# Four edits in the third and fourth layer of a one-core stack: split statistics, ScalarE's order, row stores by batch, batch additions behind the last slot

### What is the reference?

```python
x = x + L0(_gn(x))      # local correlations and a 1x1 convolution
x = x + L1(_gn(x))      # attention of 32 heads of 8 channels, softmax over the batch
x = x + L2(_gn(x))      # gram layer, below
x = x + L3(_gn(x))      # mixture of experts, below

def _gn(v, G=32, eps=1e-05):
    g = v.reshape(B_, G, C_ // G, H_, W_)
    m = jnp.mean(g, axis=(2, 3, 4), keepdims=True)
    s = jnp.var(g, axis=(2, 3, 4), keepdims=True)
    return ((g - m) / jnp.sqrt(s + eps)).reshape(v.shape)

def L2(x):
    xf = x.reshape(b, c, h * w)
    convx = jnp.einsum('oc,bcn->bon', W, xf)
    xxT = jnp.einsum('bcn,bdn->bcd', xf, xf)
    return gamma[0] * jnp.einsum('bcd,bdn->bcn', xxT, convx) + xf

def L3(x):              # tokens of 256 channels, 8 experts, the best 2 for each token
    probs = softmax(x @ gate_w.T)
    rw, sel = top_k(probs, 2)
    combine = one_hot(sel, 8) weighted by rw / sum(rw)
    for e in range(8):
        h = gelu(x @ w1[e].T) * (x @ w3[e].T)
        out = out + combine[:, e:e + 1] * (h @ w2[e].T)
    return out
```

### What was edited?

1. Statistics of layer 2, first chunk: the first 224 positions of each batch get their bn_stats before the last group's first half is added, into a buffer of their own; the last 32 positions get theirs after it. TensorE sums both with the group matrix scaled by 224/256 and 32/256 (two small ScalarE copies at the start make these). The second chunk's statistics move behind the first chunk's normalisation, and TensorE's sum of them into the batch loop. TensorE's filling matmuls (keep_busy) are laid out anew.
2. ScalarE: for batch 1 the turned copy of batch 2 and the lower block stand ahead of the deviation; for batch 3 the normalisation of layer 3's chunk 0 stands behind the copy of the gram block; for batch 7 the row copy stands ahead of the lower block; turned_rows(1) stands ahead of the deviation of layer 3's second half.
3. Token rows are stored as batches 0-1, 2, 3, then 4-5 and 6-7. VectorE makes the early plan before it adds batch 7 and finds the early experts after the statistics of layer 3's second half. TensorE turns slot 0 before the group sum of that half, with filling matmuls between.
4. In the last slots VectorE only sums the planes of batches 0, 1 and 2 (one a step); all turns on TensorE and all additions come behind the last slot. SyncE issues the stores of batches 0 and 1, not 0 to 4, ahead of the last loads.

```diff
--- before.py
+++ after.py
@@ -50,7 +50,8 @@
     SPLIT = 12
     FIRST_SLOTS = (TOP * SPLIT * P + E * (P - 1)) // P
     FIRST_BATCHES = SPLIT * P // N
-    DONE_BATCHES = 5
+    BEFORE_LAST = N - N // NG
+    DONE_BATCHES = 2
     NONE = 64.0
     YROWS = T + P
     YR = 4
@@ -118,6 +119,8 @@
         slot_e = sb("slot_e", [P, SLOTS + 1], mybir.dt.int32)
         SPC = H * BPC
         stats = sb("stats", [P, NCH, SPC, 6])
+        stats_first = sb("stats_first", [P, 1, SPC, 6])
+        group_parts = sb("group_parts", [P, 2, P])
         gn = sb("gn", [P, NCH, 4, SPC])
         gn_tmp = sb("gn_tmp", [P, NCH, SPC])
         m_bf = sb("m_bf", [P, 2, P], bf16)
@@ -295,7 +298,7 @@
 
             return slice((q % 2) * TILES + (q // 2) * HALF, (q % 2) * TILES + (q // 2 + 1) * HALF)
 
-        sums_at = {37: (0,), 38: (1, 2), 39: (3,), 40: (4,), 41: (5,)}
+        sums_at = {37: (0,), 38: (1,), 39: (2,)}
 
         def batches_at(s):
 
@@ -385,11 +388,11 @@
                     sp.dma_start(*weights[(g - 1) * HPG + i]).then_inc(w_in, 16)
             assert (NG - 2) * HPG == len(weights)
 
-            def store_rows(c):
-
-                sp.wait_ge(row_done, BPC * (c + 1))
-                sp.dma_start(row_dram[c * CH:(c + 1) * CH, 0:C].rearrange("(t p) c -> p t c", p=P),
-                             rows[:, c * TPC:(c + 1) * TPC]).then_inc(row_out[c // 2], 16)
+            def store_rows(b, n=BPC):
+
+                sp.wait_ge(row_done, b + n)
+                sp.dma_start(row_dram[b * N:(b + n) * N, 0:C].rearrange("(t p) c -> p t c", p=P),
+                             rows[:, H * b:H * (b + n)]).then_inc(row_out[b // (B // 2)], 16)
 
             def store_gates(half):
 
@@ -404,10 +407,11 @@
                              x_res[:, :, b * N:(b + 1) * N]).then_inc(out_done, 16)
 
             store_rows(0)
+            store_rows(2, 1)
             store_gates(0)
-            store_rows(1)
-            store_rows(2)
-            store_rows(3)
+            store_rows(3, 1)
+            store_rows(4)
+            store_rows(6)
             store_gates(1)
             for i in range(YR):
                 sp.wait_ge(y_out[i], 16 * ((FIRST_SLOTS - i + YR - 1) // YR))
@@ -472,7 +476,7 @@
                                              ).then_inc(y_out[k % YR], 16)
 
             pool.wait_ge(plan_done, 1)
-            pool.wait_ge(row_out[0], 16 * 3)
+            pool.wait_ge(row_out[0], 16 * 4)
             for k in range(EARLY):
                 gather(k)
             for q in range(4):
@@ -530,6 +534,8 @@
             nc.scalar.preload_act_table_set("natural_log_exp_and_others")
             act.wait_ge(first_in, 16 * FIRST)
             nc.scalar.activation(ident_neg[:], ident[:], ACT.Copy, scale=-1.0)
+            nc.scalar.activation(group_parts[:, 0], group_sb[:], ACT.Copy, scale=BEFORE_LAST / N)
+            nc.scalar.activation(group_parts[:, 1], group_sb[:], ACT.Copy, scale=1 - BEFORE_LAST / N)
 
             def squares_of(c):
                 act.wait_ge(xhat_act, BPC * (c + 1))
@@ -672,11 +678,17 @@
                 act.wait_ge(xx_turned, a + 1)
                 nc.scalar.activation(xxt[:, a % 2, 3], ps[:, 2, 3 * P:4 * P], ACT.Copy).then_inc(xx_low, 1)
 
-            for b in range(B):
+            def turned_x(b):
+
                 act.wait_ge(tr2_done, b + 1)
                 nc.scalar.activation(xt[:, b % 2], bank(b % 2), ACT.Copy).then_inc(xt_done, 1)
+
+            for b in range(B):
+                if b != 2:
+                    turned_x(b)
                 if b == 3 or b == 5:
                     deviation(3, (b - 3) // 2)
+                if b == 5:
                     normalise(3, (b - 3) // 2)
                 if b == 7:
                     act.wait_ge(cx_done, b + 1)
@@ -686,19 +698,23 @@
                 if b >= 2:
                     act.wait_ge(o_done, b - 1)
                 nc.scalar.activation(xxt[:, b % 2, 0:3], ps[:, 2, 0:3 * P].rearrange("p (k c) -> p k c", k=3), ACT.Copy).then_inc(xx_out, 1)
+                if b == 1:
+                    turned_x(b + 1)
+                    lower_block(b)
                 if b + 1 < NCH:
                     deviation(2, b + 1)
-                    lower_block(b)
+                    if b != 1:
+                        lower_block(b)
                     normalise(2, b + 1)
-                if b == B - 1:
-                    lower_block(b)
+                if b == 3:
+                    normalise(3, 0)
                 if b == 6:
                     act.wait_ge(shifted, 1)
...
                 if b >= B // 2:
                     row_copy(b - B // 2)
-                if NCH - 1 <= b < B - 1:
+                if NCH - 1 <= b:
                     lower_block(b)
             def turned_rows(s, r):
                 act.wait_ge(xtr_done, s + 1)
@@ -739,8 +755,8 @@
                                      ).then_inc(hi_placed, 1)
 
             turned_rows(0, 0)
+            turned_rows(1, 1)
             deviation(3, 2, 2)
-            turned_rows(1, 1)
             normalise(3, 2)
             normalise(3, 3)
             nc.scalar.preload_act_table(ACT.Gelu)
@@ -806,6 +822,16 @@
                 link(nc.vector.tensor_tensor(square, mean, mean, ALU.mult))
                 nc.vector.scalar_tensor_tensor(out=square, in0=scaled, scalar=2.0 / N, in1=square, op0=ALU.mult,
                                                op1=ALU.add).then_inc(gn_sums[k], 1)
+
+            def statistics_of(buf, first, width):
+
+                for h in range(H):
+                    for i in range(BPC):
+                        count(nc.vector.bn_stats(buf[:, 0, h * BPC + i], x_res[:, h, i * N + first:i * N + first + width]))
+                dve.wait_ge(dve_chain, chain[0])
+                square, mean, scaled = (view(buf, i, [[6, SPC], [3, 2]]) for i in range(3))
+                link(nc.vector.tensor_tensor(square, mean, mean, ALU.mult))
+                return nc.vector.scalar_tensor_tensor(out=square, in0=scaled, scalar=2.0 / width, in1=square, op0=ALU.mult, op1=ALU.add)
 
             def variance(k, c, n=1):
 
@@ -994,14 +1020,17 @@
             attention_steps(dve, attention_step)
             normalise_last(UNITS - 2, BQ // 2)
             normalise_last(UNITS - 1, 0)
+            dve.wait_ge(x2_added, NG - 1)
+            count(statistics_of(stats_first, 0, BEFORE_LAST))
             add_last(0)
 
             dve.wait_ge(x2_added, NG)
-            statistics(2, 0)
-            statistics(2, 1)
+            statistics_of(stats, BEFORE_LAST, N - BEFORE_LAST).then_inc(gn_sums[2], 1)
+            add_last(1)
             variance(2, 0)
             second_half(2, 0)
-            add_last(1)
+            dve.wait_ge(x2_added, NG + 1)
+            statistics(2, 1)
             dve.wait_ge(x2_added, NG + 1)
             def choose(half):
 
@@ -1260,6 +1289,8 @@
                 if b == 7:
                     for step in range(7):
                         early_slots(step)
+                if b == B:
+                    early_plan()
                 if b >= 1:
                     dve.wait_ge(o_done, b)
                     dve.wait_ge(xsum_done, b)
@@ -1280,11 +1311,10 @@
                 if b == 7:
                     for top in range(TOP):
                         place_in_slot(0, top)
-            early_plan()
-            early_experts()
             dve.wait_ge(x3_done, B)
             statistics(3, 2)
             statistics(3, 3)
+            early_experts()
             variance(3, 2, 2)
             coefficients(3, 2, 2)
             normalised_half(2)
@@ -1385,8 +1415,6 @@
                     expert_rows(s - 3, r - 3)
                 for b in batches_at(s):
                     sum_planes(b)
-                for b in batches_at(s - 1):
-                    add_batch(b)
 
             def sum_planes(b):
 
@@ -1402,14 +1430,15 @@
                                         ).then_inc(x4_done, 1)
 
             slot_steps(dve, slot_step)
-            added, summed = (sum(len(batches_at(s)) for s in range(SLOTS + 2 + i)) for i in range(2))
-            for b in range(added, summed):
+            summed = sum(len(batches) for batches in sums_at.values())
+            for b in range(FIRST_BATCHES):
                 add_batch(b)
-            for b in range(summed, B + 1):
-                if b < B:
-                    sum_planes(b)
-                if b > summed:
-                    add_batch(b - 1)
+                if b + summed < FIRST_BATCHES:
+                    sum_planes(b + summed)
+            for b in range(FIRST_BATCHES, B):
+                sum_planes(b)
+            for b in range(FIRST_BATCHES, B):
+                add_batch(b)
 
         @block.tensor
         def _(pe):
@@ -1420,9 +1449,11 @@
                     pe.wait_ge(gn_var, gn_calls(k, c) - 1)
                 if k == 1:
                     pe.wait_ge(n2_floor, NCH)
-                for i in range(2):
```

(26 more changed lines are left out.)

### What did one profiled run look like?

The page is one execution under the profiler, slowest core; times in us unless marked ns, Lnnn a source line. Parts: engine busy times, 40 slices in busy tenths (PEclk is TensorE's granted clock), DMA queues, the critical chain, the costliest instruction groups (busy, mean ns, idle before and its releaser), DMA issues.

```text
span 617.3 us, 13005 instructions
## 1 busy us (share of the span) xinstructions
PE 563.7 (91%) x4594; PEld 353.2 (57%) x4595; DVE 479.9 (78%) x872; ACT 324.5 (53%) x701; POOL 388.2 (63%) x243
## 2 busy tenths in 40 slices
PE   3998798999999999999999999898998999999992
PEld 1553456656555555655556555476985655656661
DVE  5557776799999999999999999878485863333364
ACT  2623584567676766767677676534323533333320
POOL 2200383799999999999999999633005267766531
PEclk9997796699999999999999999999998999999996
DMA  7130166232432332332333320000012223322376
GB/s 218 37 105 1 54 202 264 87 101 71 109 100 73 110 97 79 105 103 80 97 106 78 97 58 2 2 0 1 28 44 80 70 80 103 99 87 87 96 248 211
DMA packets 34272, 56.62 MB, mean 92 GB/s; under 512 B 8525, under 2 KB 21478, under 8 KB 34086
## 3 DMA queue, kind: packets, MB, share of 16 engines
q1 hardware_dynamic: 29750, 44.74, 24.0%
q0 software_dynamic: 3744, 10.39, 5.3%
q10 hardware_dynamic: 720, 0.72, 0.4%
HBM read 38.43 MB, written 17.40 MB: 90 GB/s over the span
## 4 chain that ended last, share of the span: by engine, by line
PE 34%; DVE 30%; issue 27%; DMA 5%; ACT 3%; POOL 1%; SPq 0%; ACTq 0%; POOLq 0%; DVEq 0%
DVE m_bf L957 14%; PE ps L1756 11%; PE ps L1777 5%; DVE x_hat L964 5%; PE ps L1553 2%; PE ps L1461 2%; DVE stats L803 2%; DMA k_stack<-qk_parts 1%; PE ps L1745 1%; PE ps L1766 1%; PE ps L1690 1%; PE ps L1450 1%; PE ps L1562 1%; PE ps L1637 1%; PE ps L1477 1%
## 5 line engine op out<-in xcount | busy, mean ns | idle before, releaser
L446 POOL TENSOR_TENSOR e_ring<-e_ring,x_hat 128x1024 f32<-128x1024 f32 (+1 forms) x127 | 269.8, 2127 | 33.6 <-ACT x_hat L631 21.8
L621 ACT ACTIVATE e_ring<-ps 128x1024 f32<-128x1024 f32 x128 | 131.2, 1025 | 92.6 <-PE ps L1562 92.6
L957 DVE TENSOR_REDUCE m_bf<-ps 128x128 bf16<-128x1024 f32 x128 | 154.7, 1209 | 6.1 <-PE ps L1553 6.1
L964 DVE TENSOR_REDUCE x_hat<-e_ring 128x128 f32<-128x1024 f32 x128 | 154.2, 1204 | 3.9 <-ACT e_ring L621 3.9
L1553 PE MATMUL ps<-q_stack,k_stack 72*128 72x128 bf16 x1024 | 139.6, 320 | 1.2 <-DMA k_stack<-qk_parts 1.2
L1553 PEld LDWEIGHTS ps<-q_stack,k_stack 72*128 72x128 bf16 x1024 | 104.2, 133 | 28.6 <-issue 26.4
L1562 PE MATMUL ps<-m_bf,ident_neg 128*128 128x512 bf16 x256 | 81.2, 400 | 13.7 <-DVE m_bf L957 6.2
L1581 PE MATMUL ps<-e_ring,v_slot 128*32 128x128 f32 x2048 | 86.0, 285 | 1.1 <-POOL e_ring L446 0.6
L1581 PEld LDWEIGHTS ps<-e_ring,v_slot 128*32 128x32 f32 x2048 | 50.1, 109 | 56.5 <-issue 53.0
L1756 PE MATMUL ps<-w_sb,e_ring 128*128 x156 | 75.5, 609 | 1.9 <-ACT e_ring L707 1.0
L464 POOL DMA_INDIRECT e_ring<-token_rows,slot_x x39 | 37.7, 967 | 49.6 <-DMA token_rows<-work 35.3
(11 more groups left out here) (215 smaller groups left out, 672.2 us busy)
## 6 DMA issues: line engine op xcount, KB each, us to landing
q_stack<-qk_parts SPq DMA_DIRECT2D x32, 288.0 KB
k_stack<-qk_parts SPq DMA_DIRECT2D x32, 288.0 KB
w_sb<-in_w13T_dram SPq DMA_DIRECT2D x16, 256.0 KB, 7.4
qk_parts<-e_ring SPq DMA_DIRECT2D x8, 384.0 KB, 3.2
qk_parts<-scratch SPq DMA_DIRECT2D x2, 1536.0 KB, 19.8
x_res<-in_x_dram SPq DMA_DIRECT2D x8, 256.0 KB, 3.9
w_sb<-in_w2T_dram SPq DMA_DIRECT2D x8, 256.0 KB, 7.4
token_rows<-work SPq DMA_DIRECT2D x4, 512.0 KB, 3.1
```

Source lines behind the costliest of these rows:

```text
L446: nc.gpsimd.tensor_tensor(ev, ev, view(x_hat, CH + (u % RS) * P, [[0, quads], [1, P], [0, 2]]), ALU.mult).then_inc(norm_done, 1)
L621: nc.scalar.activation(e_ring[:, u % ER, :], score_banks(v), ACT.Exp).then_inc(exp_done, 1)
L957: nc.vector.tensor_reduce(m_bf[:, u % 2], by_position(score_banks(v).rearrange("p a c -> p (a c)")), AXY, ALU.max).then_inc(max_done, 1)
L964: nc.vector.tensor_reduce(s_sum[:, u % 2], by_position(e_ring[:, u % ER, :]), AXY, ALU.add).then_inc(sum_done, 1)
```

### How fast was the old version?

| | |
|---|---|
| median of 3 runs | 620.45 us (616.24 to 620.98) |
| profiled execution, its own time | 619.12 us |
| its span | 617.3 us |
| TensorE matmul busy | 563.7 us, 91% |
| VectorE busy | 479.9 us, 78% |
| ScalarE busy | 324.5 us, 53% |
| GpSimd busy | 388.2 us, 63% |
| mean granted clock of TensorE | 0.958 |
| chain that ended last | TensorE 34%, VectorE 30%, issue 27%, DMA 5%, ScalarE 3%, GpSimd 1% |

### Did it help?

Change in run time: -0.52%.

| | before | after |
|---|---|---|
| median of 20 runs | 617.44 us (612.94 to 621.72) | 615.03 us (609.62 to 617.54) |
| ratio, with its 95% interval | | 0.9948 [0.9924, 0.9973] |
| profiled execution, its own time | 619.12 us | 610.68 us |
| its span | 617.3 us | 608.8 us |

What follows compares the result with a forecast made beforehand. The prediction took the kernel as a chain through TensorE, its ScalarE copies and short DMA and GpSimd waits. Terms 1.4 + 2.3 + 1.1 + 0.5 + 0.6 = 5.9 us off 620.45 gave 614.6, with overlap 615.0 us, range 611.5 to 619.0.

Steps and rivals of the forecast that it cites:

- ScalarE's order: Gram layer: TensorE's waits of 0.48, 1.10 and 1.16 us for ScalarE copies go; 2.7 us less 0.4 for VectorE, 2.3 counted.
- Split statistics: Start of the gram layer: bn_stats over 32 positions take about 0.5 us instead of 1.40; VectorE 1.6 us earlier, 1.4 counted.
- Rows stored by batch: Token rows before the first gather: the store's last piece is half as large and its copy earlier, 1.1 us counted.
- The clock at the first experts: First two experts' eight matmuls, 5.39 us at reduced clock: new filling may lift it, 1.9 us at even odds, 0.5 counted.
- The end: Last scatters: the last starts 1.1 us earlier without turns and additions between slots; four stores may cost half, 0.6 counted.

### Why the time came out as forecast while most of its terms did not

The forecast was 615.0 us and the median is 615.03 us, but that is partly luck: it took 5.4 us off the 620.45 us of three runs, while 20 runs put the kernel before at 617.44 us and the change takes off some 3.2 us. The base was 3 us too high and the gain over 2 us too large.

The main cause of the measured gain is the gram layer, which is 1.95 us shorter from attention's last products to its own last one (62.96 to 61.01 us in the two traces; a second trace of the kernel before has 62.98 us, and three more with the changed gram layer have 61.00 to 61.03 us); the end adds 0.5 to 1.0 us. Put back one at a time, ScalarE's order costs 1.32 us there, the split statistics 0.64 us, and the end 0.5 to 1.0 us. What the rows stored by batch win, the first experts give back.

**Split statistics: 1.4 us counted.** The first normalised x comes 1.40 us earlier, exactly as counted. But with the old statistics put back into the changed kernel the gram layer ends only 0.64 us later. The step that failed is the thought that the second chunk's statistics, moved off the first path, cost nothing where they go. TensorE's sum of them moved into the batch loop, behind batch 0's products of x with itself, and the second chunk's normalised x comes 6.78 us behind the first instead of 6.02 us; with the old statistics put back it is 6.02 us again. The chain of the kernel after (the chain that ended last: start, duration, what) runs through these products (line 1748), the sum (line 1455) and the coefficients to the second chunk's normalised x:

```profile
402.84 1.31 PE ps L1748 x8
404.14 0.36 PE ps L1455 x4
404.53 0.17 DVE gn L841
...
406.58 0.73 DVE x_hat L861 x2
```

The moved statistics also meet GpSimd. In the kernel after an operation of 8 elements a partition with two inputs takes 1.11 us at 401.88 us and ends at 402.99, just as GpSimd's addition of 400.47 plus 2.49 us ends at 402.96; the same line takes 0.17 us where GpSimd is idle. The Trainium skill, page "SBUF — State Buffer", section "Summary: rules for kernel authors", says that if VectorE has two SBUF inputs while a GpSimd operation reads SBUF, the second one to issue "fully blocks" until the first finishes; with this rule the trace agrees. The meeting costs nothing here: the statistics are done at 403.20 us, and TensorE takes up their sum at 403.98 us without having waited for them.

**ScalarE's order: 2.3 us counted.** It is worth 1.3 us. The forecast added up TensorE's waits of 0.48, 1.10 and 1.16 us. With the old order put back into the changed kernel the same three waits return, 2.74 us in all, and the layer is 1.32 us longer; beside the old statistics the order is worth 1.31 us. VectorE's copy of batch 3 starts 21.60 us behind the first normalised x with or without the first two waits, so these two were slack behind VectorE, and only the third, where a copy stood behind ScalarE's normalisation, was on the path. The chain of the kernel before says the same. From 411.8 to 430 us it holds no piece of TensorE's, only VectorE's work and short pieces of ScalarE's (0.21 us each); three of its pieces:

```profile
420.94 0.60 DVE e_ring L1254
421.54 0.67 DVE x_res L1267
422.23 1.42 DVE stats L803 x4
```

The forecast named VectorE as the next limit and took off 0.4 us for it. This is the step that failed: VectorE was the limit already, and it kept 1.4 us of the 2.74 and not 0.4.

**Rows stored by batch: 1.1 us counted.** The first gather comes 1.85 us earlier behind the gram layer (1.44 instead of 3.29 us), more than counted, and the first experts' matmuls only 0.12 us earlier (8.40 instead of 8.52). What releases it now is VectorE's early plan and no longer the landing of the rows, so the earlier plan has its part in this. The forecast read the first gather's start as the path and did not follow the other thing that TensorE waits for there. The change also puts the finding of the experts' numbers behind 3.4 us of statistics, and TensorE stood 2.53 us waiting for them. With just these five operations put ahead of the statistics again, TensorE waits 0.60 us for the gathered rows, and the first experts start 7.32 us behind the gram layer, 1.08 us earlier than in the kernel after and 1.20 us earlier than before, near the 1.1 counted. That kernel takes 610.40 us, 0.9922 [0.9891, 0.9953] of before; the interval holds the changed kernel's 0.9948, so it is the stage that shows the gain and not the whole time. This step failed, and its cause is shown. TensorE's new order has a part in it: with its old order and fillings put back, and the experts' numbers as late as in the changed kernel, the first experts start 7.84 us behind the gram layer.

**The clock at the first experts: 0.5 us counted, at even odds of 1.9.** The eight matmuls took 5.39 us in both traces of the kernel before, at a granted clock of 0.50 (1.2 GHz) for most of them, and 3.60 us in the kernel after, at 1.00. But the half-clock stretch did not go, it moved: in the kernel after it lies at 470 to 474 us, on the transposes of the token rows and the next expert:

```profile
470.00:472.00 2.00, 2.00 (x14) 1.93 (x14) 1.64 (x8) 1.34 (x3) 0.00 (x0) 0.66 0.02 8
472.00:474.00 2.00, 2.00 (x10) 1.91 (x9) 1.34 (x7) 1.34 (x4) 0.00 (x0) 0.50 0.62 209
```

(answer by stretches, kernel after; the third number from the end is the granted clock.) From the last product of the gram layer to the late plan it takes 28.63 us in both traces of before. With the new start of the experts it takes 27.56 and 27.55 us in two traces, and 29.34 and 29.22 us in two others, where TensorE's clock fell a first time right behind the 2.5 us of waiting as well. So this stage, which holds the rows' term as well, wins 1.1 us or loses 0.6 to 0.7, and over these four it is a gain of 0.2 us; four traces don't say how often it is which. The gain doesn't need the new fillings: in the one trace with the old order and fillings put back the eight matmuls took 3.70 us and the stage 27.43 us.

**The end: 0.6 us counted.** It is 0.5 to 1.0 us. The last expert starts 0.44 us earlier since no turn stands in front of it, the last scatter another 0.71 us earlier against it, and 0.2 to 0.6 us are given back in the loads and what follows, with four stores beside them. From the late plan to the end it takes 127.48 to 127.66 us in three traces with the old end and 126.63 to 127.06 us in five with the new one. The three scatters start 1.87 and 1.28 us apart, near the 1.17 us that one takes. This step was right.

**The sum.** 1.95 us in the gram layer, 0.2 us at the first experts and 0.5 to 1.0 us at the end make 2.7 to 3.2 us, beside 3.2 us (1.7 to 4.7) by the ratio. The 0.2 us is the loosest of the three. Where the two half-clock stretches come from is open: they are absent in the one trace where TensorE's waiting was broken up (0.60 and 0.54 us), but the trace with TensorE's old order and fillings, whose waits are short too (0.79 and 0.34 us), still has the later one, and a single trace of each doesn't settle it.

### What carries over to other kernels?

A wait on TensorE is worth its length only where the chain runs through TensorE: look whether the engine that ends the next shared step (here VectorE's copy) starts later for it, and take nothing from waits that this engine doesn't feel. When work is moved off one path, ask what it now stands behind: a short sum on TensorE, put behind a batch's products, took back more than half of what moving its statistics had won. When a transfer is made earlier, list all that its reader waits for, since moving one of these behind other work can give the whole gain back. Where attention's clock moves whole times by 4 us, compare stages from a common mark: two traces of the kernel before agreed within 0.2 us in every stage. Look at the clock in each stage even so, since at the first experts traces of the same code were 1.8 us apart.

### What was not expected of the hardware?

A half-clock stretch of TensorE did not follow from what the engine did just before it alone. In the kernel after, the clock was 1.00 through the 2.53 us of waiting at 458.5 to 461.1 us and fell at 470.6 us, after 9 us in which it was busy almost without a break; in the changed kernel with ScalarE's old order it fell right behind the same wait (0.59 in the stretch below) and once more 10 us later.

```profile
468.00:472.00 4.00, 3.38 (x11) 2.38 (x12) 0.79 (x6) 0.38 (x1) 3.08 (x4) 0.59 0.45 116
```

And the same 4.6 us that attention's clock (0.91 or 1.00 between 100 and 200 us) puts between two executions of unchanged code are more than the whole change is worth.
